# Expert weights of a routed layer: w1 of each block from DRAM at a register address instead of a VectorE copy

**Trace summary.** How to read it: one execution, slowest core, us unless ns; L and a number is a source line. 1 busy time by engine, 2 the same in 40 slices (tenths; PEclk the granted TensorE clock), 3 DMA queues, 4 the chain that set the end, 5 groups by cost and what they waited for, 6 DMA issues and landing times.

```text
span 225.0 us, 4349 instructions
## 1 busy us (share of the span) xinstructions
PE 187.4 (83%) x1474; PEld 139.0 (62%) x1481; DVE 141.8 (63%) x328; ACT 108.7 (48%) x210; POOL 97.4 (43%) x163
## 2 busy tenths in 40 slices
PE   7599879999999999959999999998710569999930
PEld 6558545555556677736666666676600559999920
DVE  7148699888885269776535678547450107989950
ACT  2154368888888523636445588621120035655510
POOL 7003866666604011099135552203027400688882
PEclk9999999999999999995555899999755588999985
DMA  6880000000000000000000009208201160000100
GB/s 151 215 198 0 0 3 0 4 1 0 0 0 1 3 0 0 3 0 0 0 3 0 0 1 290 81 0 276 99 1 47 47 180 0 12 29 20 30 11 0
DMA packets 10769, 9.62 MB, mean 43 GB/s; under 512 B 1511, under 2 KB 8304, under 8 KB 10755
## 3 DMA queue, kind: packets, MB, share of 16 engines
q1 hardware_dynamic: 9248, 7.85, 12.7%
q0 software_dynamic: 736, 1.06, 1.6%
q10 hardware_dynamic: 771, 0.51, 1.0%
HBM read 7.37 MB, written 2.51 MB: 44 GB/s over the span
## 4 chain that ended last, share of the span: by engine, by line
PE 63%; POOL 14%; DVE 8%; issue 6%; DMA 5%; ACT 2%; SPq 0%; POOLq 0%; ACTq 0%; DVEq 0%
PE ps L528 16%; PE ps L536 11%; PE ps L519 8%; POOL out L443 7%; PE ps L508 5%; POOL rstd L448 4%; PE ps L548 3%; PE ps L472 3%; POOL slots L437 3%; DMA x<-in_x 3%; PE ps L521 2%; PE ps L610 2%; DVE prob L894 2%; DVE mx L889 2%; PE ps L555 2%
## 5 line engine op out<-in xcount | busy, mean ns | idle before, releaser
L386 POOL TENSOR_SCALAR kx<-ks_all,head_mask 128x512 fp32r<-128x512 f32 (+1 forms) x64 | 37.7, 607 | 32.0 <-DVE ks_all L296 15.7
L528 PE MATMUL ps<-ident,prob 128*128 128x128 f32 (+1 forms) x256 | 45.9, 310 | 0.9 <-ACT prob_t L748 0.7
L748 ACT ACTIVATE prob_t<-ps 128x512 f32<-128x512 f32 (+1 forms) x64 | 37.0, 588 | 13.3 <-PE ps L528 12.5
L894 DVE TENSOR_TENSOR prob<-ps,mx 128x1024 f32<-128x1024 f32 (+1 forms) x32 | 32.4, 1012 | 15.8 <-PE ps L528 15.6
L528 PEld LDWEIGHTS ps<-ident,prob 128*128 128x128 f32 (+1 forms) x256 | 33.7, 163 | 10.2 <-issue 7.5
L889 DVE TENSOR_REDUCE mx<-ps 128x8 f32<-128x1024 f32 (+1 forms) x32 | 32.3, 1009 | 6.1 <-PE ps L521 3.8
L762 ACT ACTIVATE prob<-prob 128x1024 f32<-128x1024 f32 (+1 forms) x32 | 28.4, 887 | 14.8 <-DVE prob L894 14.6
L519 PE MATMUL ps<-kx,qs 128*128 128x512 f32 (+1 forms) x64 | 25.8, 482 | 4.5 <-POOL qs L351 1.5
L536 PE MATMUL ps<-prob_t,v_row 128*32 128x128 f32 (+1 forms) x512 | 29.5, 309 | 0.0
L637 PE MATMUL ps<-ones 128*128 128x128 f32 x68 | 13.1, 369 | 13.5 <-issue 12.5
L842 ACT ACTIVATE prob_t<-ps,b_cur 128x128 f32<-128x128 f32 x60 | 17.3, 368 | 12.1 <-PE ps L710 12.1
(11 more groups left out here) (139 smaller groups left out, 259.2 us busy)
## 6 DMA issues: line engine op xcount, KB each, us to landing
av_all<-in_L_ffn_w SPq DMA_DIRECT2D x1, 2048.0 KB, 9.0
slots<-pad SPq DMA_DIRECT2D x1, 975.0 KB, 7.7
qs_all<-slots SPq DMA_DIRECT2D x1, 520.0 KB, 4.4
x<-in_x SPq DMA_DIRECT2D x2, 256.0 KB, 5.7
b_all<-in_L_ffn_b SPq DMA_DIRECT2D x1, 512.0 KB, 3.5
context<-in_ctx ACTq DMA_DIRECT2D x1, 308.0 KB
qs_all<-slots SPq DMA_DIRECT2D x1, 260.0 KB, 3.0
out<-qs_all POOLq DMA_INDIRECT x15, 2.3
```

The source lines that it names most:

```text
L386: last = g.tensor_scalar(c.kx[:, slot, :, j, :], c.ks[:, :, b, 0:c.n_keys], head_mask[:, j:j + 1], 1.0, ALU.mult, ALU.mult)
L528: last = tr(bank(PT + n)[0:c.n_keys, j * S:(j + 1) * S], c.prob[:, g * J + j, :], ident[:])
L748: copy = lambda o, i: nc.scalar.activation(o, i, ACT.Copy)
L894: v.tensor_tensor(o, sc, m.unsqueeze(3).broadcast_to([S, 2, J, c.n_keys]), ALU.subtract).then_inc(c.s_shifted, 1)
```

**Starting point.**

| | us |
|---|---|
| median of 3 runs | 215.99 |
| the three runs | 214.9, 215.99, 222.95 |
| span of the profiled execution | 225.0 |
| TensorE busy | 187.4 (83%) |
| VectorE busy | 141.8 (63%) |
| ScalarE busy | 108.7 (48%) |
| GpSimd busy | 97.4 (43%) |
| mean granted TensorE clock | 0.879 of full speed |

**Computes.**

```python
x_flat = x.reshape(-1, D)                          # 1024 x 128
router_probs = jax.nn.softmax(x_flat @ gate_w, axis=-1)
expert_idx = jnp.argmax(router_probs, axis=-1)
expert_w = jnp.take_along_axis(router_probs, expert_idx[:, None], axis=1)[:, 0]
out = jnp.zeros_like(x_flat)
for e in range(NUM_EXPERTS):                       # 8, w1[e] 128 x 512, w2[e] 512 x 128
    h = jax.nn.gelu(x_flat @ w1[e] + b1[e], approximate=False)
    y = h @ w2[e] + b2[e]
    sel = expert_idx == e
    out = out + jnp.where(sel, expert_w, 0.0)[:, None] * y
x = _layernorm(x + out)
```

**Modification.** The load of all of w1 and VectorE's copies of w1 and b1 are gone. SyncE waits for `expert_of`, reads 15 numbers into registers and loads w1 of each block from DRAM at a register address into one of three buffers: the first three ahead of the wait for the sorted rows, each further one when `up` of the block three before it has ended. ScalarE reads the 15 numbers too, takes b1 at a register offset, and its loop is unrolled. TensorE and ScalarE each wait for one thing more where the copies' semaphore used to order them.

```diff
--- before.py
+++ after.py
@@ -106,8 +106,7 @@
         b1_t = sb("b1_t", [P, E * FC])
         b2_all = sb("b2_all", [P, E, D])
         gate_w = sb("gate_w", [D, E])
-        w1_cur = sb("w1_cur", [D, 2, FF])
-        b1_cur = sb("b1_cur", [P, 2, FC])
+        w1_cur = sb("w1_cur", [D, 3, FF])
         s_w_qkv = sem("s_w_qkv")
         s_small = sem("s_small")
         s_w_cross = sem("s_w_cross")
@@ -234,7 +233,6 @@
         n_ended = sb("n_ended", [1, 16])
         expert_of = sb("expert_of", [1, 16], I32)
 
-        w1_all = av_all[:].rearrange("p b n -> p (b n)").rearrange("p (e f) -> p e f", e=E)
         w2_all = ks_all[:].rearrange("p g b s -> p (g b s)").rearrange("p (e c d) -> p e c d", e=E, c=FC)
         qs_flat = qs_all[:].rearrange("p g b s -> p (g b s)")
         xin = qs_flat[:, 0:NB * RW].rearrange("p (j r) -> p j r", j=NB)
@@ -254,11 +252,10 @@
         s_place_ps = sem("s_place_ps")
         s_slot_of = sem("s_slot_of")
         s_expert_of = sem("s_expert_of")
-        s_w1_all = sem("s_w1_all")
+        s_w1_cur = [sem(f"s_w1_cur{slot}") for slot in range(3)]
         s_w2_all = sem("s_w2_all")
         s_sorted = sem("s_sorted")
         s_xin_t_ps = sem("s_xin_t_ps")
-        s_cur = sem("s_cur")
         s_up_ps = sem("s_up_ps")
         s_hid = sem("s_hid")
         s_down_ps = sem("s_down_ps")
@@ -334,14 +331,22 @@
             sp.dma_start(slots.rearrange("(j p) r -> p j r", p=P), pad[:].unsqueeze(1).broadcast_to([P, NB, RW])).then_inc(s_prefilled, 16)
             sp.wait_ge(cross.s_kx, B)
             sp.dma_start(w2_all, t["L0_ffn_w2"].rearrange("e (c p) d -> p e c d", p=P)).then_inc(s_w2_all, 16)
-            sp.wait_ge(cross.s_back, NCH)
-            sp.dma_start(w1_all, t["L0_ffn_w1"].rearrange("e d f -> d e f")).then_inc(s_w1_all, 16)
 
             sp.wait_ge(cross.s_qs, B)
+            def load_w1(j):
+                sp.dma_start(w1_cur[:, j % 3, :], t["L0_ffn_w1"][bass.ds(experts[j], 1)].rearrange("a d f -> d (a f)")).then_inc(s_w1_cur[j % 3], 16)
+
+            sp.wait_ge(s_expert_of, 1)
+            experts = [sp.value_load(expert_of[0:1, j:j + 1], min_val=0, max_val=E - 1) for j in range(NB)]
+            for j in range(3):
+                load_w1(j)
             sp.wait_ge(s_sorted, 16 * B)
             by_block = slots.rearrange("(j p) r -> p j r", p=P)
             for s_load, (first, end) in zip(s_xin, LOADS):
                 sp.dma_start(xin[:, first:end, :], by_block[:, first:end, :]).then_inc(s_load, 16)
+            for j in range(3, NB):
+                sp.wait_ge(s_up_ps, 2 * (j - 3) + 2)
+                load_w1(j)
 
 
         @block.gpsimd
@@ -705,9 +710,11 @@
 
             def up(j, slot):
 
-                pe.wait_ge(s_cur, j + 1)
+                pe.wait_ge(s_w1_cur[j % 3], 16 * (j // 3 + 1))
+                if j >= 2:
+                    pe.wait_ge(s_hid, 2 * (j - 2) + 2)
                 for c in range(FC):
-                    last = mm(bank(2 * slot + c // 2)[:, c % 2 * P:(c % 2 + 1) * P], w1_cur[:, slot, c * P:(c + 1) * P],
+                    last = mm(bank(2 * slot + c // 2)[:, c % 2 * P:(c % 2 + 1) * P], w1_cur[:, j % 3, c * P:(c + 1) * P],
                               xin_t[:, j, :], start=True, stop=True)
                     if c % 2:
                         last.then_inc(s_up_ps, 1)
@@ -834,23 +841,26 @@
             act.wait_ge(s_xin_t_ps, 1)
             quad_to_sb(copy, 0)
 
-            def hidden(j, slot):
-
+            def hidden(j):
+                slot = j % 2
                 for c in range(FC):
                     if c % 2 == 0:
                         act.wait_ge(s_up_ps, 2 * j + 1 + c // 2)
-                    last = nc.scalar.activation(hid[:, slot, c, :], bank(2 * slot + c // 2)[:, c % 2 * P:(c % 2 + 1) * P], ACT.Gelu, bias=b1_cur[:, slot, c:c + 1])
+                    last = nc.scalar.activation(hid[:, slot, c, :], bank(2 * slot + c // 2)[:, c % 2 * P:(c % 2 + 1) * P], ACT.Gelu,
+                                                bias=b1_of[:, bass.ds(experts[j], 1), c:c + 1].rearrange("p a c -> p (a c)"))
                     if c % 2:
                         last.then_inc(s_hid, 1)
 
-            hidden(0, 0)
+            b1_of = b1_t[:].rearrange("p (e c) -> p e c", e=E)
+            act.wait_ge(s_expert_of, 1)
+            experts = [act.value_load(expert_of[0:1, j:j + 1], min_val=0, max_val=E - 1) for j in range(NB)]
+            hidden(0)
             act.wait_ge(s_xin_t_ps, 3)
             quad_to_sb(copy, 2)
-            for j in (1, 2):
-                hidden(j, j % 2)
-            with act.Fori(1, NB // 2) as p:
-                hidden(2 * p + 1, 1)
-                hidden(2 * p + 2, 0)
+            for j in range(1, NB):
+                if j >= 2:
+                    act.wait_ge(s_down_ps, j - 1)
+                hidden(j)
 
 
         @block.vector
@@ -1031,13 +1041,6 @@
 
             row = lambda a: a.rearrange("p a n -> p (a n)")
 
-            def load_w1(j, slot):
-
-                v.tensor_copy(w1_cur[:, slot, :], row(w1_all[:, bass.ds(experts[j], 1), :]))
-
-            def load_b1(j, slot):
-                v.tensor_copy(b1_cur[:, slot, :], b1_t[:, bass.ds(experts[j] * FC, FC)]).then_inc(s_cur, 1)
-
             def add_b2(j):
 
                 if j % 4 == 0:
@@ -1048,15 +1051,9 @@
             def block_out(j, slot, loads, first=False):
 
 
-                if loads:
-                    dve.wait_ge(s_up_ps, 2 * j + 2)
-                    load_w1(j + 2, slot)
                 if not first:
                     dve.wait_ge(s_fin_stats, j)
                     v.bn_aggr(mv[:, 1 - slot, :], stats[:, 1 - slot, :]).then_inc(s_fin_mv, 1)
-                if loads:
-                    dve.wait_ge(s_hid, 2 * j + 2)
-                    load_b1(j + 2, slot)
                 if not first:
                     variance(j - 1, 1 - slot)
                 if loads:
@@ -1080,11 +1077,7 @@
                                 rstd[:, slot:slot + 1], ALU.subtract, ALU.mult).then_inc(s_fin, 1)
 
             dve.wait_ge(s_expert_of, 1)
-            dve.wait_ge(s_w1_all, 16)
             experts = [dve.value_load(expert_of[0:1, j:j + 1], min_val=0, max_val=E - 1) for j in range(NB)]
-            for j in range(2):
-                load_w1(j, j)
-                load_b1(j, j)
             for q in range(1, len(QUADS), 2):
                 dve.wait_ge(s_xin_t_ps, q + 1)
                 quad_to_sb(v.tensor_copy, q)
```

**Outcome.** Change in run time: +2.8%.

The changed kernel takes 222.25 us for 216.22 (medians of all four runs of each; the single times of the changed kernel are 220.28, 221.65, 222.85 and 231.25). The ratio is 1.028, with a 95% interval of 1.020 to 1.036: slower beyond the noise, though the interval begins at the 2% mark, so that a loss of over 2% is likely and not certain. Traces are compared here from the cast of the slots (`slot_of`) on, and not by whole spans.

The account below looks back on a forecast made before the run. The prediction took GpSimd to set the pace of the expert stage, through its power and indirect store, not TensorE or VectorE. Quicker blocks (-1.4 us) and a later start (+1.0) summed to -0.4 us, giving 215.5 us, range 212.5 to 219.0.

Parts of the forecast that it names:

- ScalarE's register offsets fall into its slack: Expert stage, ScalarE: taking b1 at register offsets was to be absorbed by its idle time; no term in the sum.
- GpSimd sets the pace of the blocks, and losing the copies quickens it: Expert stage: if VectorE's copies stretch GpSimd's 1.94 us period to 1.94 from 1.83, some 13 blocks give back 1.4 us.
- the later start: Start of expert stage: 768 KB of w1 issued ahead of the sorted rows delays their transfer up to 1.6 us; taken as +1.0.
- w1 arrives in time in the steady blocks: Later w1 loads: two periods, 3.9 us and more, against 1.1 us for 256 KB and some two of latency.
- the forecast's way to a loss: Register loads hinder each other or w1 holds sorted rows 3.4 us, and copies never slowed GpSimd: about 219.4 us; no separate chance.

**Why the prediction was wrong.**

The prediction was 215.5 us with a range of 212.5 to 219.0 and a chance of 0.09 for slower by over 2%; the kernel took 222.25 us for 216.22, a ratio of 1.028 with an interval of 1.020 to 1.036.

**The main cause is the place of ScalarE's fifteen register reads.** The reads, which put the expert numbers of the fifteen blocks into ScalarE's registers, stand behind its copy of the first transposed rows and ahead of the first Gelu. Each takes 0.53 us (a load of 0.27, a register operation of 0.15 and gaps), the fifteen 7.7 us. Only the first number is needed there, and all fifteen had been ready for some 17 us (from 154.7 to 172.0). TensorE can still make the w1 products of two blocks and the other transposes, then it waits 4.0 us. With the reads moved ahead of the wait for the transposed rows, and nothing else changed, the kernel took 215.2 and 215.3 us where the changed kernel took 220.3 to 222.9, and the expert stage took 59.00 us for 65.56. With the reads and the b1 offsets put into the kernel before, and its w1 copies kept, the same hole of 11.30 us appeared between the first transpose and the first w2 product (6.21 before). That kernel took 219.4 and 220.0 us. With the w1 part alone, and no reads on ScalarE, there was no loss (ratio to the kernel before 1.002, 0.997 to 1.007).

**The step that failed** was "ScalarE's register offsets fall into its slack". It priced only the offsets in the steady blocks, where it holds: ScalarE has 1.14 us of work per block of 1.83 us. It put the reads that fill the registers at nothing, though the same fifteen reads were counted for SyncE and though VectorE's had shown 9.89 us. The runs showed 6.6 us for them in its place. For SyncE they run while GpSimd scatters; for ScalarE the program orders them behind the scattered rows' arrival. The forecast would have needed the line of the diff on which they stand, and not only the engine.

**The clock made it worse.** TensorE's granted clock, low when the rows arrived, had risen by the w1 products of block 1 (0.84 of full speed, 1.26 us for eight instructions). After the 4.0 us of waiting it was 0.50, the 1.2 GHz level, and the next products took 2.07, 1.91 and 1.92 us; at 1.00, the 2.4 GHz level, they take 1.06. With products of ones filling the wait, and the reads left in place, the granted clock stayed at 1.00, the time fell from 221.65 (the median without the run of 231.25) to 219.44 us, and the stage by 2.52 us. So the reads cost 4.0 us of waiting and 2.5 us of clock, 6.6 in all, in a stage that gains 1.5 elsewhere and loses 1.1 at its start.

**Right: GpSimd sets the pace of the blocks, and losing the copies quickens it.** The forecast was -1.4 us, as the period of a block (one `rstd` to the next) would fall from 1.94 to 1.83 us. GpSimd's indirect store fell from 1.10 to 0.94 us, the period to 1.83, and the rest of the stage from 32.18 to 30.70 us, -1.48. The section "Who interferes with whom" of the Trainium skill's page "SBUF — State Buffer" says that a VectorE copy which runs in a mode that uses both ports takes the pair that it shares with GpSimd, and that the engine that comes second waits. The trace agrees in direction: 1.10 us with the copies, 0.94 without; that the port pair is the reason is shown by no run. Both kinds of copy matter, and the small ones more than their size suggests: with only the 128x4 copies of b1 left the period was still 1.90 us on average, with only the 128x512 copies of w1 left 1.93.

**Right in size by luck, wrong in mechanism: the later start.** I took +1.0 us for the load of the sorted rows queuing behind 768 KB of w1. The first transpose did come 1.12 us later, but that load took 2.96 us as before (3.01). What became slower is the landing of the last scattered rows, 3.49 us for 2.28, as the w1 loads go out while the scatter is still in flight. In all four traces with the first w1 loads ahead of the rows it took 3.49 to 4.07 us, in the four without 2.28 or 2.29. One of these four is the kernel with ScalarE's reads moved up and the w1 loads issued behind the rows; there the time went into waiting 2.46 us for w1.

**Right: w1 arrives in time in the steady blocks**, 2.7 us from issue to landing with two periods to go, and TensorE waited for none of them. And the forecast's way to a loss, that the register reads of the engines hinder each other, did not occur: TensorE's idle time over its own fifteen was 12.48 us with two engines reading, 12.52 with three, and 12.52 with four, when ScalarE's were moved up.

**What stays open.** By the traces the stage is 7.0 us longer than before; the measured times differ by 6.0. With the b1 part alone the stage is 6.1 us longer and the time only some 3.5. In both profiles of the kernel before the stage starts some 12 us later than in the changed kernel, and its first transposes ran at a granted clock of 1.00 for 0.50 (0.66 us for 1.11 to 1.12 in all others, and in the first profile 1.56 for 2.07 in the first w1 product, together 1.0 us). In the runs compared its stage is probably longer than in those two profiles; this wasn't seen in a trace. That 1.0 us would account for the first mismatch but not for the whole 2.6 us of the second, and what else is in it is not known. The comparison of the reads moved up against the reads in place doesn't rest on it: 6.56 us by the stage, 6.3 by the times of the two profiled runs (221.65 and 215.33).

**What to carry to other kernels.**

Reading a number into a register cost 0.53 to 0.66 us of the engine's own queue here, and a list of them is a serial block in program order: put it where the engine would wait anyway, or read only what the next instruction needs. When a diff gives an engine reads or other queue work, find what the engine has just waited for at that line and who waits for its next result; an engine with much slack in the steady loop can have none at that line. A stall of TensorE is to be priced with the products behind it, here 2.5 us on top of 4.0.

**What else the runs showed of the hardware.**

ScalarE's fifteen reads took 7.7 us, 0.53 us each, while VectorE's took 9.9 us, 0.66 each; a load alone took 275 ns on ScalarE, 267 on SyncE and 314 on VectorE. The section "Instruction fetch mechanics" of the Trainium skill's page "Runtime: NRT & Kernel Launch" puts a register load at about 200 ns even in bulk; the loads here are longer, the measurement decides, and with the instructions around them each number costs 2.6 to 3.3 times that. A copy of 128x4 elements on VectorE, with a mean of only 0.27 us, was enough to keep GpSimd's period at 1.90 us instead of 1.83. Three loads of 256 KB from DRAM in flight stretched the landing of an indirect store to DRAM from 2.28 to 3.49 us.
